# Parts of queries and keys stored row by row, and stack loads with an outermost dimension of 16 or 32

**Profiler page.** The page is one execution under the profiler, slowest core; times in us unless marked ns, Lnnn a source line. Parts: engine busy times, 40 slices in busy tenths (PEclk is TensorE's granted clock), DMA queues, the critical chain, the costliest instruction groups (busy, mean ns, idle before and its releaser), DMA issues. The chain is left out here.

```text
span 1685.8 us, 31618 instructions; the slowest of 8 cores (1675.4 to 1685.8 us)
## 1 busy us (share of the span) xinstructions
PE 1464.3 (87%) x13140; PEld 1041.9 (62%) x13140; DVE 947.3 (56%) x1890; ACT 652.2 (39%) x1243; POOL 139.3 (8%) x234
## 2 busy tenths in 40 slices
PE   6655999999999956899998999978797789798978
PEld 2543444444444343899997999945686445485547
DVE  5544888888878315954439543366322455455545
ACT  3411666666666703211102111047432345424542
POOL 2100121212121210000000000000000000310022
PEclk9765999999999958999999999989798799999998
DMA  6341122212120021222112211030298400000000
GB/s 179 126 150 64 40 51 51 51 48 52 47 54 17 9 72 41 72 63 63 51 38 56 70 61 52 13 79 1 75 235 210 140 1 1 1 30 23 1 1 16
DMA packets 82382, 101.38 MB, mean 60 GB/s; under 512 B 21180, under 2 KB 65820, under 8 KB 80575
## 3 DMA queue, kind: packets, MB, share of 16 engines
q1 hardware_dynamic: 68510, 94.75, 19.9%
q0 software_dynamic: 9216, 2.18, 0.9%
q10 hardware_dynamic: 4546, 2.95, 0.6%
HBM read 85.75 MB, written 13.20 MB: 59 GB/s over the span
## 5 line engine op out<-in xcount | busy, mean ns | idle before, releaser
L1084 DVE TENSOR_REDUCE a0s_mx<-PS 128x1 f32<-128x512 f32 (+3 forms) x688 | 350.0, 563 | 91.8 <-PE PS L1139 85.1
L1114 ACT ACTIVATE a0s_PT<-PS 128x1024 f32<-128x1024 f32 (+1 forms) x208 | 201.4, 993 | 124.2 <-PE PS L1162 120.3
L1139 PE MATMUL PS<-a0s_KS,a0s_QS 49*128 49x512 f32 (+3 forms) x688 | 218.2, 433 | 24.6 <-PEq L678 13.6
L1178 PE MATMUL PS<-a0s_PT,a0s_VU 128*17 128x384 f32 (+3 forms) x1856 | 192.7, 431 | 0.8 <-ACT a0s_PT L1114 0.8
L1139 PEld LDWEIGHTS PS<-a0s_KS,a0s_QS 49*128 49x128 f32 x688 | 116.1, 201 | 94.6 <-DVE a0s_mx L1084 55.7
L1162 PE MATMUL PS<-a0s_QS,a0s_KS 51*128 51x512 f32 (+3 forms) x640 | 164.1, 420 | 12.0 <-DMA a0s_QS<-a0s_mrow 10.3
L1419 PE MATMUL PS<-f_B,f_w_hi 128*128 128x424 f32 x384 | 138.2, 360 | 18.0 <-DVE f_tmp L1508 10.0
L1460 ACT ACTIVATE f_tmp<-PS,f_sh 128x424 f32<-128x424 f32 x64 | 39.3, 615 | 258.6 <-PE PS L1421 248.3
L1420 PE MATMUL PS<-f_B,f_w_hi 128*128 128x424 f32 x384 | 136.9, 356 | 0.0
L1421 PE MATMUL PS<-f_B,f_w_lo 128*128 128x424 f32 x384 | 136.7, 356 | 0.0
L1420 PE MATMUL PS<-f_A,f_w_hi 128*128 128x424 f32 x320 | 113.4, 354 | 0.0
(11 more groups left out here) (250 smaller groups left out, 2469.3 us busy)
## 6 DMA issues: line engine op xcount, KB each, us to landing
strip<-kpad SPq DMA_DIRECT2D x32, 600.0 KB, 6.4
f_raw<-in_h SPq DMA_DIRECT2D x32, 512.0 KB
a0s_QS<-q_parts SPq DMA_DIRECT2D x29, 256.0 KB
k_parts<-a0p_parts SPq DMA_DIRECT2D x16, 256.0 KB, 3.1
q_parts<-a0p_parts SPq DMA_DIRECT2D x8, 512.0 KB, 5.7
f_raw<-in_w SPq DMA_DIRECT2D x16, 256.0 KB
a0s_KS<-k_parts SPq DMA_DIRECT2D x29, 128.0 KB
a0s_QS<-q_parts SPq DMA_DIRECT2D x29, 128.0 KB
```

Source lines behind the costliest of these rows:

```text
L1084: nc.vector.tensor_reduce(mx[h % 2][:, q, 2 * j + half:2 * j + half + 1], ps[:, 0:width(q, j, half)], AX_X, ALU.max).then_inc(p1_read, 1)
L1114: nc.scalar.activation(pt[:, :, lo:(qc + 1) * T0], PS[:, at:at + 2, lo - qc * T0:T0], ACT.Exp).then_inc(exp_done, 1)
L1139: nc.tensor.matmul(ps[:, 0:w], QS[h % RING][tile(half, STK), q * P:(q + 1) * P], KS[h % RING][tile(half, STK), j * T0:j * T0 + w], start=n ...
L1178: mm = nc.tensor.matmul(PS[32 * g:32 * g + HD0 + 1, OB, i0 * P:T0], VU[h % RING][:, kt], probs[:, g, i0:], start=(kt == 0), stop=(kt >= ends),
```

**Timings so far.**

| what | value |
|---|---|
| time, three runs | median 1750.16 us (1687.48 to 1763.75) |
| profiled execution, its own time | 1687.58 us |
| span of its slowest core (4) | 1685.8 us (others from 1675.4) |
| TensorE matmuls (PE) busy | 1464.3 us, 87% |
| VectorE / ScalarE / GpSimd busy | 947.3 / 652.2 / 139.3 us |
| score stage, first to last matmul of the scores | 108.4 to 591.1 us |
| stack loads, repeated queries | 29 whole ones on the SyncE queue, 256 KB each |
| idle ahead of the score matmuls of pass 1 and pass 2 by line | 24.6 and 12.0 us of PE |

**Computes.**

```python
h = _layernorm(x) * (1 + ca) + sa
Q, K, V = (h @ W.T + b).reshape(b, s, 16, 16)          # each with its own W, b
Qt = einsum('bqhf,hfg->bqhg', Q, W_cross)
scores_cross = einsum('bqhd,bkhd->bhqk', Qt, K)
K_mixed = einsum('hfg,bkhg->bkhf', M, K)               # M from shift_weights
scores_conv = einsum('bqhf,bkhf->bhqk', Q, K_mixed)
scores = (gt * scores_cross + (1 - gt) * scores_conv) * hd ** -0.5
attn = softmax(where(causal, scores, -inf))
x = x + ga * (einsum('bhqk,bkhd->bqhd', attn, V) @ Wo.T + bo)
...
x = x + gb * ffn(...)              # layer 0, then the long convolution and the local attention of layer 1
```

**Modification.** q_parts and k_parts are laid out with the high and the low row of a feature side by side. The store of the parts goes to the new places. The two loads with a repetition (queries, outermost dimension 2; keys, outermost dimension 2) are replaced: the repeated queries are loaded as 16 rows, each to two neighbouring partitions; the keys come as 32 rows, high and low by turns, and 16 rows of key-high once more. The rows of the stack are in another order, with the same three products: high by high, high by low, low by high. The number of loads and the bytes are the same.

```diff
-        self.q_parts = dram("q_parts", [2, D, S])
-        self.k_parts = dram("k_parts", [2, 2, D, S // 2])
+        self.q_parts = dram("q_parts", [D, N_PARTS, S])
+        self.k_parts = dram("k_parts", [2, D, N_PARTS, S // 2])
...
         blocks = slice(first // 2, end // 2)
-        twice = lambda ap: ap.broadcast_to([2, *ap.shape[1:]])
-        queue.dma_start(qs[at:at + 2 * HD0, first:end].bitcast(F32), twice(q[HI:HI + 1, rows, first:end])).then_inc(done, 16)
-        queue.dma_start(ks[at + HD0:at + 3 * HD0, blocks].bitcast(F32), twice(k[HI:HI + 1, half, rows, blocks])).then_inc(done, 16)
-        queue.dma_start(ks[at:at + HD0, blocks].bitcast(F32), k[LO, half, rows, blocks]).then_inc(done, 16)
-        queue.dma_start(qs[at + 2 * HD0:at + 3 * HD0, first:end].bitcast(F32), q[LO, rows, first:end]).then_inc(done, 16)
+        n = end - first
+        twice = q[rows, HI, first:end].unsqueeze(1).broadcast_to([HD0, 2, n])
+        queue.dma_start(qs[at:at + 2 * HD0, first:end].bitcast(F32), twice).then_inc(done, 16)
+        queue.dma_start(ks[at:at + 2 * HD0, blocks].bitcast(F32), k[half, rows, :, blocks].rearrange("r a s -> (r a) s")).then_inc(done, 16)
+        queue.dma_start(ks[at + 2 * HD0:at + 3 * HD0, blocks].bitcast(F32), k[half, rows, HI, blocks]).then_inc(done, 16)
+        queue.dma_start(qs[at + 2 * HD0:at + 3 * HD0, first:end].bitcast(F32), q[rows, LO, first:end]).then_inc(done, 16)
...
-                            dst = core.k_parts[part, half].rearrange("(c p) s -> p c s", p=P)[:, :, own]
+                            dst = core.k_parts[half, :, part].rearrange("(c p) s -> p c s", p=P)[:, :, own]
...
-                        dst = core.q_parts[part].rearrange("(c p) s -> p c s", p=P)[:, :, ALL.at(u)]
+                        dst = core.q_parts[:, part].rearrange("(c p) s -> p c s", p=P)[:, :, ALL.at(u)]
```

**Estimate beforehand.** The prediction took TensorE to set the score stage's pace, with waits for loads only at its start. From 1687.6 us it took off 21.1 us for three waits and 2 us for the barrier, giving 1664 us, range 1648 to 1683.

**After the run.** Faster: a run takes 1.2% less time than it did.

The changed kernel takes 0.9875 of the time of the kernel before, with a 95% interval of 0.9853 to 0.9898. That is 1.25% or 21.1 us off 1687.6 us, inside the band of 2%. The medians of all ten runs of each are 1668.43 and 1689.42 us; some executions of either kernel run several per cent longer with a lower clock on one die or both, and the comparison leaves these out, as it must the 1750.16 us shown above. The profiled execution of the changed kernel took 1665.72 us. Its slowest core is core 2; the rows here are of core 4 (span 1663.2 us), the core that the rows of before are from.

The account below looks back on a forecast made before the run.

Parts of the forecast that it names:

- the band of 2%: Whole kernel: the forecast's middle outcome, a time within 2% of the kernel before, given a chance of 0.71.
- The main cause: Stack loads at the score stage's start: an outermost dimension of 2 was read as two DMA engines' worth of work.
- the steady part of the score stage: From 340 to 420 us: TensorE busy 78.54 of 80 us, reloads four heads ahead, so faster loads buy nothing.
- three waits at its opening: Score stage's start: TensorE's waits of 2.93, 7.84 and 10.29 us were to go, 21.1 us off the path.
- Why the maxima were late: Score stage's start: head 0's maxima, issued at 145.57 us, were used 14.1 us later, behind queued loads.
- the barrier: Ahead of the score stage, 13.55 us long: last stores queue behind the first stack loads; 2 us to be saved.
- A side remark of the forecast: Score stage's start: about 4 MB of loads take about 22 us instead of some 50, and arrive before the maxima.
- The way to slower: Steady part: reload rows on all sixteen queues delay maxima 3 us in each of 15 heads, ending at about 1711 us.

**Why the prediction was right, and where it was not.**

**The main cause, as predicted.** The outermost dimension of the stack loads alone makes the gain: with 16 rows outermost and the old place in memory the kernel took 0.9876 of the time before, and with the new place and a repetition of 2 outermost 0.9979 (0.9959 to 1.0000), against 0.9875 for both together. The repeated loads ran on about two DMA engines: behind a reload (the load of a later head's stack) the DMA share was 0.11 to 0.13 of sixteen at 39 to 51 GB/s, and with 16 rows it is 0.87 from 205 to 210 us and then zero. The Trainium skill states this in "DMA: Bandwidth & Descriptors", section "Rules for kernel authors": the slowest dimension that is not 1 sets the number of engines, and a leading broadcast of c copies confines a DMA to at most c of them. The trace agrees, 0.13 x 16 = 2.1 engines for c = 2.

**Where the time lay, as predicted.** The forecast said that the steady part of the score stage has nothing to gain and that the gain is three waits at its opening: 2.93 us for queries, 7.84 us for the rows behind head 1's stack and 10.29 us for the row maxima, 21.1 us in all. All three are gone, the opening from the first matmul of pass 1 to the first of pass 2 fell from 51.32 to 30.25 us, and that is 21.1 us. These are figures of one core: on three of the eight, waits for queries took 10.4 to 11.0 us and the maxima 4.1 to 4.5, and the mean opening fell by 21.5 us, from 51.7. That the sum met core 4 to the tenth is partly luck. With the loads of the steady part put back to an outermost 2, and the opening left at 16 and 32, the kernel took 0.9843 (0.9812 to 0.9873) of the time before, so the reloads bring nothing that shows. The time saved by the whole change is 1.25% of 1687.6 us, 21.1 us.

**Why the maxima were late, as predicted.** The forecast had them wait behind queued loads. They are a small transfer, but were read 14.1 us after their issue, and 3.2 us after it in the changed kernel. When the old loads were kept and one head's loads were issued behind the first maxima instead of ahead, the first wait vanished, pass 2 began 12.6 us sooner after pass 1, and the next head's maxima were read 13.7 us after their issue; that kernel took 1.0015 (0.9998 to 1.0032) of the time before. So the maxima do queue behind the loads. That they wait for the same two engines, and not for something else that the queue's transfers share, is argued: the DMA share is a mean over sixteen engines, and no run shows them one by one.

**What missed: the barrier.** A further 2 us were to come from the barrier ahead of the stage, where I had the last stores of the parts queue behind the first stack loads on two engines. On the mean of the eight cores the barrier went from 13.0 to 12.4 us, 0.6 us, and the stage opened at 107.5 us before and 107.9 after, so nothing of it reached the end. The stores had not been waiting for the narrow loads. With the loads alone widened and the old place in memory they landed 3.2 us (keys) and 5.4 us (queries) after issue, where before it was 3.2 and 5.3 (means over the cores of each core's median), and the barrier took 12.5 us. In the changed kernel the stores even took longer, 3.9 and 5.9 us. For the keys most of that belongs to the new place in memory, as the kernel with the new place and the old loads has 3.7 us; for the queries (5.4 us there) the runs don't separate it. What sets the length of the barrier stays open. The ratio puts the time after at 1666.5 us (0.9875 x 1687.6), 2 us above the forecast's sum of 1664.5 (1687.6 - 21.1 - 2). That is the size of this term, though the interval, 1662.8 to 1670.4 us, is wider.

A side remark of the forecast was off too: that 4 MB or so of loads, all four heads', would be there before the maxima, in 22 us. The fourth head's loads are issued behind the first maxima (139.38 us, after 135.94). What stood ahead, 2.9 MB (two and a half heads of 1152 KB), was done by about 130 us, some 21 us after its first issue at 108.71: the DMA share was 1.08 from 124 to 128 us, then 0.11 and 0.00. The sum doesn't hang on it.

**The way to slower did not come.** The fear was that full reload rows on all sixteen engines would delay the maxima in every head. In the changed kernel no matmul waits for the DMA of the maxima from 175 to 600 us, on any core: a reload is out of the way within some 12 us (198 to 210 us), long before the next maxima at about 219.

**Why not more.** The opening now has another bound. From 108.9 to 139.2 us VectorE is busy 27.95 of 30.3 us and TensorE 28.83, at a granted clock of 0.50, the lower of its two levels (1.2 of 2.4 GHz), and the only waits of TensorE's matmuls behind the barrier, up to 175 us, are short ones for VectorE's maxima (2.1 us in all). The clock stays at 0.50 though TensorE is busy nearly all the time; it rises once pass 2 is under way (0.77 from 148 to 152 us, then 1.00). The stretch is 30.25 us to the hundredth on seven of the eight cores, where it had spread from 49.89 to 53.52: what is left is computation at the lower clock, not transfer.

**What to carry to other kernels.**

Loads whose outermost dimension is a repetition of 2 ran on about two of sixteen engines here (DMA share 0.11 to 0.13): put the rows outermost and the repetition inside, which a change of the load's loops does without moving a byte in memory (0.9876 with the loops alone). Look for the cost where a consumer stands directly behind the load (the opening of a stage, a small transfer queued behind a big one), since in the steady part the slow prefetch was free (0.9843 with the old form of the loads back there). Issuing one head's loads behind the first maxima moved the wait to the next head and gained nothing (1.0015); only width worked the backlog off sooner.

**What was not expected of the hardware.**

An idle stretch of TensorE cost more than its length. In the kernel with the old loads that issued one head's loads behind the first maxima, the wait came in mid-stage, from 175 to 183.5 us: 8.51 us of idle. The granted clock had been 1.00; it was 0.57 from 176 to 180 us, 0.50 from there to 196 us, and 0.87 from 196 to 200. So from 185 to 200 us it was 0.60 instead of 1.00, with 95 matmuls in place of 139. By these figures I estimate 8.5 + 15 x 0.40 = 14.5 us; the loss from the first to the last pass-2 matmul was 14.7 us. In the opening this second part is missing, as the clock there stands at 0.50 with or without the waits.

The spread loads also lengthen other transfers: the stores of the heads' sums (34 KB each, from GpSimd's queue) land 8.3 us after issue in the changed kernel and 5.7 before, on the mean over the cores of each core's median. With the loads of the steady part put back to an outermost 2 it is 5.9 us, so the wide reloads make the difference. No cost of it shows: TensorE's wait at the end of the score stage is 10.7 us after and 10.5 before.
